# Last places of the h and hc rings reordered, first image's load and dilation and the last convolutions rearranged

**Profile.** One profiled execution on the slowest core, in us unless ns is written; L12 is line 12 of the kernel. 1 busy time (PEld: TensorE's weight loads), 2 busy tenths in 40 slices (PEclk: granted clock), 3 DMA queues, 4 the chain that ended last, 5 costly groups with the idle time before them and its releaser, 6 DMA issues.

```text
span 14718.6 us, 164375 instructions
## 1 busy us (share of the span) xinstructions
PE 12490.3 (85%) x27626; PEld 4914.0 (33%) x27626; DVE 13645.9 (93%) x11707; ACT 9618.0 (65%) x18363; POOL 13562.3 (92%) x6104
## 2 busy tenths in 40 slices
PE   4888888888888888888888888888888888888886
PEld 1333333333333333333333333333333333333332
DVE  4999999999999999999999999999999999999994
ACT  4666666666666666666666666666666666666664
POOL 4999999999999999999999999999999999999994
PEclk9999999999999999999999999999999999999998
DMA  3344443434434344443444434344343444434442
GB/s 89 110 117 122 116 123 108 126 114 114 123 110 130 108 116 123 114 125 108 117 123 115 123 109 124 116 114 123 110 131 108 114 124 115 125 109 117 124 114 76
DMA packets 1258544, 1701.84 MB, mean 116 GB/s; under 512 B 402220, under 2 KB 551156, under 8 KB 1257268
## 3 DMA queue, kind: packets, MB, share of 16 engines
q1 hardware_dynamic: 1257364, 1689.83, 40.0%
HBM read 1525.80 MB, written 124.13 MB: 112 GB/s over the span
## 4 chain that ended last, share of the span: by engine, by line
PE 29%; DVE 23%; issue 22%; POOL 15%; ACT 5%; DMA 3%; SPq 1%; DVEq 1%; POOLq 1%; ACTq 0%
PE y_ps L1110 17%; DVE h L1248 12%; POOL hc L662 12%; DVE u_in L1232 8%; PE proj_ps L1064 3%; POOL u_in L639 2%; PE side_ps L1121 2%; PE b_ps L1162 2%; DMA c_sb<-bc_dram 2%; DVE vmax L1219 1%; ACT a_ps L852 1%; PE y_ps L1107 1%; PE side_ps L1096 1%; DMA z<-x_dram 1%; PE side_ps L1099 1%
## 5 line engine op out<-in xcount | busy, mean ns | idle before, releaser
L662 POOL TENSOR_TENSOR hc<-h,c_sb 128x1024 f32<-128x1024 f32 x4096 | 9597.7, 2363 | 725.4 <-DVE h L1248 543.1
L1248 DVE TENSOR_TENSOR_SCAN h<-a_ps,carry,u_in 128x512 f32<-128x512 f32 x7168 | 8762.0, 1264 | 284.9 <-POOL hc L662 152.9
L1110 PE MATMUL y_ps<-hc,ident 128*128 128x512 f32 x16400 | 8140.0, 622 | 636.2 <-POOL hc L662 573.4
L852 ACT ACTIVATE a_ps<-dt,a_neg 128x512 f32<-128x512 f32 x8192 | 5575.3, 687 | 4417.2 <-DVE h L1248 4392.4
L1110 PEld LDWEIGHTS y_ps<-hc,ident 128*128 128x128 f32 x16400 | 3118.6, 196 | 4393.1 <-issue 3066.3
L1232 DVE TENSOR_TENSOR u_in<-dtx,b_ps 128x1024 f32<-128x1024 f32 x2816 | 3363.2, 1194 | 82.2 <-PE b_ps L1162 78.8
L639 POOL TENSOR_TENSOR u_in<-dtx,b_sb 128x1024 f32<-128x1024 f32 x1282 | 3032.7, 2366 | 0.1
L1162 PE MATMUL b_ps<-b_parts,select 96*128 96x512 bf16 x2816 | 1114.7, 396 | 1185.2 <-DVE u_in L1232 1183.6
L1248 DVE TENSOR_TENSOR_SCAN h<-a_ps,u_in 128x512 f32<-128x512 f32 x1024 | 1199.6, 1207 | 257.3 <-POOL hc L662 146.5
L1162 PEld LDWEIGHTS b_ps<-b_parts,select 96*128 96x128 bf16 x2816 | 280.2, 99 | 2682.1 <-DVE u_in L1232 2143.0
L1064 PE MATMUL proj_ps<-u_ln,w_x 128*128 128x512 f32 x2064 | 971.6, 593 | 4.6 <-ACT u_ln L804 3.7
(11 more groups left out here) (107 smaller groups left out, 7266.4 us busy)
## 6 DMA issues: line engine op xcount, KB each, us to landing
c_sb<-bc_dram SPq DMA_DIRECT2D x4100, 256.0 KB, 3.2
b_sb<-bc_dram SPq DMA_DIRECT2D x1284, 256.0 KB, 3.2
raw<-x SPq DMA_DIRECT2D x68, 512.0 KB
x_dram<-vmax SPq DMA_DIRECT2D x68, 512.0 KB, 4.6
z<-x_dram SPq DMA_DIRECT2D x68, 512.0 KB, 7.8
out<-raw SPq DMA_DIRECT2D x272, 128.0 KB
x_dram<-x SPq DMA_DIRECT2D x129, 256.0 KB, 3.8
x<-x_dram SPq DMA_DIRECT2D x136, 224.0 KB, 8.1
```

The source lines that it names most:

```text
L662: pool.tensor_tensor(hc[:, ring_at(c * S + s, HC_RING)], h[:, ring_at(c * S + s, H_RING)], c_sb[:, s // C_GROUP % C_RING, s % C_GROUP:s % ...
L852: act.activation(a_ps[:, a_slot(c * S + s, half)], dt[:, c % 2, half], ACT.Exp, scale=a_neg[:, at:at + 1]).then_inc(a_made, 1)
L1110: mm = pe.matmul(y_ps[:, half], ident[:, :], hc[:, ring_at((c * S + s) % (NC * S), HC_RING), half], start=False, stop=(s == S - 1), skip_g ...
L1248: dve.tensor_tensor_scan(h[:, r, half], a_ps[:, a_slot(c * S + s, half)], u_in[:, s % U_RING, half], start, ALU.mult, ALU.add).then_inc(h_ ...
```

**Starting point.**

| what | value |
| --- | --- |
| time, median of 3 runs | 14727.23 us (14719.27 to 14730.22) |
| profiled execution: time, span | 14720.38 us, 14718.6 us |
| busy share of the span: VectorE (DVE), GpSimd (POOL), TensorE (PE), ScalarE (ACT) | 93%, 92%, 85%, 65% |
| idle time of POOL ahead of the `hc` products (L662), by what ended it | DVE `h` 543.1 us in 571 waits; PE `y_ps` 122.0 us in 39; DMA `c_sb` 58.6 us in 49 |
| idle time of DVE ahead of the scans (L1248) that POOL `hc` ended | 299.4 us in 191 waits |
| first band's four maxima on DVE (L1219, L1222) | 77.54 to 85.0 us, in two pairs of 3.89 and 3.54 us |
| loads of the first `x1`: first one issued, first use | 135.87 us, 154.74 us |
| last image: `z` loads on the chain, last step on the chain that is a convolution, end | 14542.12 us, 14701.00 us, 14718.6 us |

**Reference program.**

```python
x = x + dilation_3x3(gn(x))                     # max of 3x3, border -2
x = x + mamba_block(gn(x), ...)                 # pixel-unshuffle by 4, layer norm, projections, scan
    # per token: h = h * exp(dt * A) + (dt * x) * B;  y = sum over the 32 states of h * C
x = x + conv3x3(gn(x), w2, b2)
x = x + conv3x3(gn(x), w3, b3)
```

**Change tried.**

- **Rings.** `ring_at` gives the last four steps of an image the places 0, 1, 0, 2 (steps 252 to 255) where it gave 0, 1, 2, 0. Step 0 of the next image, at place 0, then comes two steps after that place's last user, where it came one after; step 254 comes two after its place's last user, where it came three after.
- **First image.** Three of four pieces of the image are loaded from ScalarE's queue at the very start, the fourth and the halo rows from SyncE's. The dilation uses two sets of `norm` and `vmax` (the second lies in `h`), and each band of `x1` is loaded as soon as it is stored, half the channels by each of two queues. The convolutions' weights are made on DVE behind the dilation.
- **Last convolutions.** They use `proj_ps` and `side_ps` in turn, begin when the first part of the padded image is there, and 12 of 16 rows of the output are stored after six of eight blocks, the rest from two queues.

```diff
-            whole = NC * S // ring * ring
-            return n % ring if n < whole else n - whole
+            whole = (NC * S - RING_END) // ring * ring
+            return n % ring if n < whole else LAST_IN_RING[n - whole]
...
+RING_END, LAST_IN_RING = 4, (0, 1, 0, 2)
...
+    if use[0] == "conv_last":
+        return 1 - use[2] % 2
...
+        norms = (norm[:, :, :], in_h[:, 0:(R + 2) * (W + 2)].rearrange("p (r w) -> p r w", w=W + 2))
+        vmaxs = (vmax[:, :, :], in_h[:, (R + 2) * (W + 2):(2 * R + 2) * (W + 2)].rearrange("p (r w) -> p r w", w=W + 2))
...
+        def load_first_x1(engine, k, channels):
+            engine.wait_ge(first_rows_out[k], 16)
+            for ch in channels:
+                engine.dma_start(x1[ch * R * R:(ch + 1) * R * R, :].rearrange("p (g l w) -> p g l w", l=BANDS, w=TW)[:, :, k],
+                                 x1_dram[ch].rearrange("(g l) r q w -> l (r q) g w", l=BANDS)[k]).then_inc(x1_in, 16)
...
+            load_raw_rows(sp, 0, RAW_PIECES - 1)
             sp.wait_ge(setup_p, SETUP_P)
-            sp.wait_ge(setup_v, SETUP_V)
+            load_raw_halo(sp, 0)
...
-            for piece in range(RAW_PIECES):
-                load_raw(0, piece)
             for k in range(BANDS):
-                store_x1_rows(0, k)
-            sp.wait_ge(setup_a, 2)
-            for part in range(2):
-                load_x1(0, part, range(C))
+                store_x1_rows(None, k)
+                if k:
+                    load_first_x1(sp, k - 1, range(C // 2))
+            load_first_x1(sp, BANDS - 1, range(C // 2))
...
+            for piece in range(RAW_PIECES - 1):
+                load_raw_rows(act, 0, piece)
             act.preload_act_table_set(LOG_EXP)
...
             for k in range(BANDS):
-                normalise_band(0, k)
-            act.wait_ge(x1_in, X1_DMAS * 16)
+                normalise_first(k)
+            for k in range(BANDS):
+                load_first_x1(act, k, range(C // 2, C))
+            act.wait_ge(x1_in, X1_FIRST * 16)
...
             for k in range(BANDS):
                 for step in range(1, 5):
-                    dilate(0, k, step)
+                    dilate_first(k, step)
+            prepare_weights()
...
-                    pe.wait_ge(padded_done, (b * 2 + n) * PAD_PARTS + PAD_PARTS)
+                    pe.wait_ge(padded_done, (b * 2 + n) * PAD_PARTS + (PAD_PARTS if name == "conv" else k // 2 + 1))
...
-            for k in range(BANDS):
-                store_output(B, B - 1, k, "conv_last")
-            sp.wait_ge(stored, (B + 2) * BAND * 16)
+            for n_done, first, last in ((NC - 2, 0, BAND - 2 * CB), (NC, BAND - 2 * CB, BAND)):
+                for k in range(n_done - 2, n_done):
+                    sp.wait_ge(banks[bank_of(("conv_last", 1, k))][2], read(B, "conv_last", 1, k))
+                for r in range(BAND if first == 0 else BAND // 2):
+                    store_rows(sp, B - 1, r, first, last)
```

More of the change, by code:

```diff
@@ L284, in build @@
         gated = sem("y_gated")
+        banks = ((proj_ps, proj_filled, proj_emptied), (side_ps, side_filled, side_emptied))
+        first_norm = sem("first_bands_normed")
+        first_max = sem("first_bands_maxima")
+        first_sum = sem("first_bands_summed")
+        first_rows_out = [sem(f"first_band_out{k}") for k in range(BANDS)]
         block = ctx.enter_context(nc.Block())
+        in_h = h[:, :, :, :].rearrange("p a b t -> p (a b t)")
+        norms = (norm[:, :, :], in_h[:, 0:(R + 2) * (W + 2)].rearrange("p (r w) -> p r w", w=W + 2))
+        vmaxs = (vmax[:, :, :], in_h[:, (R + 2) * (W + 2):(2 * R + 2) * (W + 2)].rearrange("p (r w) -> p r w", w=W + 2))
         def used(b, *use):
@@ L378, in build, with image_rows, load_raw_rows, load_raw_halo @@
         N_WEIGHTS = 33
-        X1_DMAS = 2 * C
+        X1_DMAS, X1_FIRST = 2 * C, BANDS * C
         UNITS, GROUPS = NC * S * NH, S // C_GROUP
-        SETUP_V = 4 + NH + TAPS + 2 * (9 + 6)
-        SETUP_P = 7
+        SETUP_V = 5 + NH + TAPS + 2 * (9 + 6)
+        SETUP_P = 8
+        FIRST_NORM = [2, 3, 4, 6]
         DIL_AT = [4 + 6 * (k + 1) + 1 + (k == BANDS - 1) for k in range(BANDS)]
         DIL = DIL_AT[-1]
+        def image_rows(image):
+            return x[bass.ds(image, 1)].rearrange("o c (g r) w -> (o c g) (r w)", r=BAND)
+        def load_raw_rows(engine, image, piece):
+            rows = BAND // RAW_PIECES
+            engine.dma_start(raw[:, 1 + piece * rows:1 + (piece + 1) * rows, :],
+                             image_rows(image)[:, piece * rows * W:(piece + 1) * rows * W]).then_inc(raw_in, 16)
+        def load_raw_halo(engine, image):
+            img = image_rows(image)
+            engine.dma_start(raw[1:P, 0:1, :], img[0:P - 1, (BAND - 1) * W:]).then_inc(raw_in, 16)
+            engine.dma_start(raw[0:P - 1, BAND + 1:, :], img[1:P, 0:W]).then_inc(raw_in, 16)
+        def load_first_x1(engine, k, channels):
[3 more added lines that the diff above has]
+                                 x1_dram[ch].rearrange("(g l) r q w -> l (r q) g w", l=BANDS)[k]).then_inc(x1_in, 16)
+        def store_rows(engine, image, r, first, last):
+            rows = raw[r // R * C * R + r % R:(r // R + 1) * C * R:R, 1 + first:1 + last, :]
+            dst = out[bass.ds(image, 1)].rearrange("o c (g r) w -> r (o c) g w", r=BAND)[r]
+            engine.dma_start(dst[:, first:last], rows).then_inc(stored, 16)
         @block.sync
@@ L425, in load_raw @@
             def load_raw(image, piece):
[L427 to L430, removed]
+                load_raw_rows(sp, image, piece)
                 if piece == 0:
-                    sp.dma_start(raw[1:P, 0:1, :], img[0:P - 1, (BAND - 1) * W:]).then_inc(raw_in, 16)
-                    sp.dma_start(raw[0:P - 1, BAND + 1:, :], img[1:P, 0:W]).then_inc(raw_in, 16)
+                    load_raw_halo(sp, image)
             def store_x1_rows(number, k):
-                sp.wait_ge(dil, number * DIL + DIL_AT[k])
+                if number is None:
+                    sp.wait_ge(first_sum, k + 1)
+                else:
+                    sp.wait_ge(dil, number * DIL + DIL_AT[k])
                 sp.dma_start(x1_dram.rearrange("c (g l) r q w -> l (c g) r (q w)", l=BANDS)[k],
-                             vmax[:, :, 0:W]).then_inc(x1_rows_out, 16)
+                             (vmaxs[k % 2] if number is None else vmax)[:, :, 0:W]
+                             ).then_inc(first_rows_out[k] if number is None else x1_rows_out, 16)
             def load_x1(number, part, channels):
@@ L498, in load_edge @@
             def load_edge(b, n, k, conv="conv"):
-                if k < 2:
+                if k >= 2:
+                    sp.wait_ge(banks[bank_of((conv, n, k - 2))][1], used(b, conv, n, k - 2))
+                if conv == "conv_last":
+                    sp.wait_ge(padded_done, (b * 2 + n) * PAD_PARTS + min(PAD_PARTS, (2 * k + 2) * PAD_PARTS // NB + 1))
+                elif k < 2:
                     sp.wait_ge(padded_done, (b * 2 + n) * PAD_PARTS + PAD_PARTS)
-                else:
-                    sp.wait_ge(side_filled, used(b, conv, n, k - 2))
                 for dw in range(3):
@@ L511, in store_output @@
                 sp.wait_ge(side_emptied, read(b, conv, 1, NC - 1))
[L512 to L517, removed]
+                for r in range(k * R, (k + 1) * R):
+                    store_rows(sp, image, r, 0, BAND)
+            load_raw_rows(sp, 0, RAW_PIECES - 1)
             sp.wait_ge(setup_p, SETUP_P)
-            sp.wait_ge(setup_v, SETUP_V)
+            load_raw_halo(sp, 0)
             sp.dma_start(x2_dram.rearrange("t p w -> p t w"),
                          z[:, :].rearrange("p (t w) -> p t w", w=TW)).then_inc(x2_out, 16)
-            for piece in range(RAW_PIECES):
-                load_raw(0, piece)
+            sp.wait_ge(setup_a, 2)
             for k in range(BANDS):
-                store_x1_rows(0, k)
-            sp.wait_ge(setup_a, 2)
-            for part in range(2):
-                load_x1(0, part, range(C))
+                store_x1_rows(None, k)
+                if k:
+                    load_first_x1(sp, k - 1, range(C // 2))
+            load_first_x1(sp, BANDS - 1, range(C // 2))
+            sp.sem_inc(x1_rows_out, BANDS * 16)
             store_c(0, -1)
@@ L584, in _ @@
                     load_edge(B, n, k, "conv_last")
-            for k in range(BANDS):
-                store_output(B, B - 1, k, "conv_last")
-            sp.wait_ge(stored, (B + 2) * BAND * 16)
+            for n_done, first, last in ((NC - 2, 0, BAND - 2 * CB), (NC, BAND - 2 * CB, BAND)):
[3 more added lines that the diff above has]
+                    store_rows(sp, B - 1, r, first, last)
+            sp.wait_ge(stored, (B + 1) * BAND * 16 + 2 * BAND * 16)
             for r in range(C_RING):
@@ L596, in _ @@
             pool.memset(w_edge[1][:, :], 0.0).then_inc(edge_zero, 1)
-            pool.memset(raw[:, :, :], 0.0).then_inc(setup_p, 1)
```

(108 more changed lines are left out.)

**Effect.** Run time stayed within half a per cent, down by 0.47%.

The kernel after takes 14651.95 us (median of 5 executions, 14638.37 to 14660.72), the kernel before 14724.59 us; the ratio is 0.9953, with a 95% interval of 0.9942 to 0.9963. That is 72.6 us faster, half of the 141 to 144 us that were forecast, and above the range of 14540 to 14635 us. The profiled execution took 14660.72 us, the slowest of the five; its span is 14658.9 us.

The account below looks back on a forecast made before the run. VectorE and GpSimd together, each above 90% busy, were taken to bound most of the span, and one chain of dependent work its two ends. The gains 60 + 51 + 33 = 144 us gave 14583 us, range 14540 to 14635.

Parts of the forecast that it names:

- the rings' term: At the 15 image borders, the new places let step 0's scans run under step 255's product: 60 us gained.
- I keep about 4 us of each border: Of GpSimd's 6.74 us idle at each of 15 borders, about 4 us count as gain: 60 us.
- The closer places of the last steps: Step 254, two steps behind its place's last user, stalls GpSimd 13 us more per border: 195 us; slower 0.02.
- The start, 51 us: Ahead of the loop: image there 20 us earlier, bands 21 us, loads of x1 band by band about 10 us.
- The end, 33 us: Last convolutions: copy hidden by second bank 16 us, earlier start on padding 5 us twice, earlier stores 7 us.

**Why the prediction was wrong.**

**The main cause.** The new places of the rings gave nothing, because a wait for the next rows of C stood right behind the one that they took away. With the rings alone changed, GpSimd's waits for TensorE at step 0 fell by 98.8 us over the 15 borders between images, and its waits at step 4 rose by 88.3. The row of C for step 4, which SyncE loads, stands in SyncE's queue behind the load of the next image, and that load's two sets of halo rows (the row above and the row below each band), 127 rows of 1 KB each, went packet after packet for 11.1 us. With the rings alone the kernel took 14726.75 us, ratio 1.0003 (0.9994 to 1.0013); with the whole change 14651.95, with the image's load left out of the loop 14550.93, and with the load kept but its halo rows cut into 112 and 15 rows 14551.47 us. The last two differ from the kernel after by 101 and 100 us, of which 8 in the last are the shorter start. In the kernel after the waits at step 4 were 100.6 us, summed over 15 borders, each ended 0.2 us after the row's landing; in these two nothing is left of them. The time missed the forecast by 69 us: 60 are the rings' term, about 16 a loop that became longer, and start and end gave 5 more than forecast.

**"I keep about 4 us of each border", 60 us.** The forecast counted GpSimd's 6.74 us of waiting for TensorE at a border, and kept about 4 us of them as gain. This step failed: it came out at zero. That the wait for TensorE would go was right: over the borders it fell from 98.8 us to nothing. The forecast named rows of C as what may fill the gap, but behind the output stores. The trace of the kernel before showed more: at the first border the product of step 4, which begins 13.2 us after that of step 0, already waited for its row of C.

```profile
1136.72 2.35 POOL L662 TENSOR_TENSOR hc<-h,c_sb 128x1024 f32<-128x1024 f32 x1 [0.35 <-DMA c_sb<-bc_dram]
```

At all 15 borders of the kernel before, this product starts 0.2 us after the row's landing. So that row was due at the same moment as the work, and whatever came earlier was bound to run into it. Its landing hung on the product of step 255, through SyncE's turn of the loop and the image's load, and not on step 0: from the end of step 255's product to the landing it is 20.1 us before and 19.9 after. The test that was left out is to follow the second queue over the border and ask what its next transfers hang on.

**The closer places of the last steps.** The forecast's way to a slower kernel was that step 254, two steps behind its place's last user, would stall GpSimd. In the kernel after GpSimd waits 5.2 us at that step in 15 borders, 4.5 for TensorE and 0.7 for VectorE. This did not matter.

**The start, 51 us.** The stretch ahead of the loop got 56.5 us shorter. The image came 21.0 us earlier (20 forecast); from the first maximum to the last band's store it takes 34.4 us where it took 55.4, 21.0 less (21 forecast); from there to the first use of `x1` 7.55 us where it took 21.8, 14.3 less (10 forecast). The halo rows are in this stretch too: the image's pieces had landed at 29.3 us and the halo only at 39.6, and with the halo cut in two the stretch ahead of the loop is 8 us shorter again.

**The end, 33 us.** The stretch behind the loop got 32.4 us shorter. Fourteen blocks at 5.57 us and not 6.85 are 17.9 us (16 forecast), the padding's 8.03 us became 2.19 twice, 11.7 us (10 forecast), and from the last block to the end it is 13.3 us where it was 15.9, 2.6 less (7 forecast): half of the output's stores, with a quarter of its rows, still follow the last block. That the sum fits is in part luck: two terms were a little low and one too high.

**What stays open.** Start and end gave 89 us and the time fell by 73, so the loop became some 16 us longer; no term of the sum stood for that. The rings are not the reason: with the rearranged ends and the old places the time is the same, 14654.41 us. Most of it shows at steps 180 to 182 of an image, where rows of C stand behind loads of `x1`. There each product starts 0.2 us after its row's landing in both kernels, whatever the profile names, and the waits are 65.2 us in all before, 65.5 with the rings alone, 82.2 after and 93.7 with the ends alone. They are longer with the rearranged ends, then; why these should change a place in the middle of the loop was not found. With the image loaded in eight pieces, the same ends and the new places, they are 46.7 us, which is not explained either. Nor was the cut halo run with the old places of the rings, so the gain of that pair is not divided between the two; before, all the waits at step 4 of a border were 12.7 us.

The Trainium skill (DMA: Bandwidth & Descriptors, "Why a DMA increments its semaphore by 16 and not by 1") says that a load is spread over the largest number of DMA engines, up to 16, that divides its slowest dimension, and that "127 partitions put everything on one". The traces agree: 254 packets of 0.048 us went one after another for 11.1 us with 127 rows, and within 1.9 us with 112 and 15; the packets' records do not name their engine. By that rule the C row's sixteenth part, on the engine that had the halo, would come late, and it landed 4 us after the other fifteen.

**What to carry to other kernels.**

Before counting a wait's whole idle time as a gain, move the work that waits to its new time and look which of its other inputs is there: an input that lands just in time now (0.35 us of waiting) becomes the next limit, whole. Follow the queue that brings it back to what its transfers hang on, here the step before the border and the next image's load in front. And look at the packets of small loads one by one: here 254 KB of halo rows, in two loads of 127 rows, took 11.1 us where the 512 KB in front of them had landed within 4.5 us of their issue, and cutting each load into 112 and 15 rows removed the wait behind them.

**What was not expected of the hardware.**

Two loads of 127 rows of 1 KB moved 254 packets in 11.1 us, about 23 a microsecond and two at most at a time; cut into 112 and 15 rows the same packets ran within 1.9 us, up to 177 starting in one. In the same stretch SyncE's issues were held as well: the second halo load and the two C rows behind it took 3.29 and 5.76 us to issue, and 0.33 and 0.83 us with the cut. At each border of the kernel after 3.4 to 3.6 us passed between SyncE's last issue of one turn of its loop and the first of the next.
